# Expert mixture: gate weights repeated over the partitions by DMA through DRAM instead of by TensorE and VectorE

## The edit

The four spreads on TensorE and the four copies on VectorE in each step are gone. The turn adds the high and low parts of the gate weights in PSUM and leaves both halves of the tokens on separate partitions (`turn_summed`), ScalarE copies them as fp32 with the factor 0.5 (`place_summed`), and SyncE writes the 8 x 186 numbers of each half to DRAM, waits for that, and reads them back with a partition step of zero, four experts to a DMA, into `e_weights`, which now has two buffers of all eight experts. The gate is spread over two steps: logits of group i + 2 and operations 0 to 4 at the end of step i, operations 5 to 11 at the start of step i + 1, the turn at part 5 instead of 7, in a PSUM bank of its own (`GT`). The order of VectorE's work is changed accordingly. The selector matrix of 1024 fp16 columns is no longer loaded.

```diff
...
@@ -1007,8 +1007,9 @@
-    def __init__(self, k, phase, experts, weight_scale, softmax_first, weights, bias, rev):
+    def __init__(self, k, phase, experts, weight_scale, softmax_first, weights, bias, rev, summed=False):
         self.k, self.nc, self.E, self.by, self.soft = k, k.nc, experts, weight_scale, softmax_first
+        self.low_at = D if summed else experts
         self.w, self.bias, self.rev = weights, k.c(bias), k.c(rev)
@@ -1019,7 +1020,7 @@
         self.parts = k.sb(f"{phase}_parts", [T, GB, 128], F16)
-        self.wt = k.sb(f"{phase}_wt", [128, 2, N], F16)
+        self.wt = k.sb(f"{phase}_wt", [128, 2, N // 2]) if summed else k.sb(f"{phase}_wt", [128, 2, N], F16)
         (self.s_log, self.s_dve, self.s_act, self.s_pool, self.s_tr, self.s_wt, self.s_zero) = (
@@ -1157,7 +1158,7 @@
         pool.wait_ge(self.s_pool, at + 5)
-        v.tensor_tensor(self.parts[:, :, E:2 * E], self.dense[:, :, :], self.parts[:, :, 0:E], ALU.subtract).then_inc(self.s_pool, 1)
+        v.tensor_tensor(self.parts[:, :, self.low_at:self.low_at + E], self.dense[:, :, :], self.parts[:, :, 0:E], ALU.subtract).then_inc(self.s_pool, 1)
     def turn(self, pe, g, out):
@@ -1167,6 +1168,20 @@
         last.then_inc(self.s_tr, 1)
+    def turn_summed(self, pe, g, out):
+        pe.wait_ge(self.s_pool, self.POOLS * g + self.POOLS)
+        for j in range(2):
+            for m, part in enumerate(halves()):
+                for s, half in enumerate(halves()):
+                    last = self.nc.tensor.matmul(out[half, j * T:(j + 1) * T], self.parts[:, 2 * s + j, part],
+                                                 self.k.ch("identh")[0:T, 0:T], start=m == 0, stop=m == 1)
+        last.then_inc(self.s_tr, 1)
+    def place_summed(self, act, g, p, turned):
+        act.wait_ge(self.s_tr, g + 1)
+        self.nc.scalar.activation(self.wt[:, p, :], turned, ACT.Copy, scale=0.5).then_inc(self.s_wt, 1)
     def place(self, act, g, p, turned):
...
@@ -1187,27 +1202,48 @@
         n = k.norms["e"]
-        gate = Gate(k, "e", E0, WS0, False, (k.hi["g0w"], k.lo["g0w"]), "g0b", "rev0")
+        gate = Gate(k, "e", E0, WS0, False, (k.hi["g0w"], k.lo["g0w"]), "g0b", "rev0", summed=True)
         RING, AHEAD, PAIRS, HALF = 8, 4, E0 // 2, N // 2
...
         hid = k.sb("e_hidden", [128, RING, N])
-        ws = k.sb("e_weights", [128, 2, 2, HALF])
+        ws = k.sb("e_weights", [128, 2, E0, HALF])
         part = k.sb("e_weighed", [128, 2, HALF])
...
         yt = k.sb("e_yt", [128, 2, HALF + OVER])
-        HB, YB, WB, XB = 0, 4, 6, 7
+        HB, YB, GT, XB = 0, 4, 6, 7
         bank = k.bank
-        s_xt, s_h, s_g, s_wb, s_ws, s_y, s_part, s_acc, s_yt, s_ytr = (k.sem("e_" + x) for x in (
-            "x_columns", "hidden", "gelus", "weights_spread", "weights_copied", "chunks_added", "experts_weighed",
+        s_xt, s_h, s_g, s_put, s_y, s_part, s_acc, s_yt, s_ytr = (k.sem("e_" + x) for x in (
+            "x_columns", "hidden", "gelus", "weights_put", "chunks_added", "experts_weighed",
             "experts_added", "outputs_summed", "outputs_turned"))
+        s_got = [k.sem(f"e_weights_spread{h}") for h in range(2)]
         block = ctx.enter_context(nc.Block())
...
         b1, b2 = k.c("b1"), k.c("b2")
-        sel = k.ch("sel0").rearrange("p (e m) -> p e m", e=E0)
         def of_pair(b):
             return bank[b][:, 0:N].rearrange("p (e n) -> p e n", e=2)
+        @block.sync
+        def _(sp):
+            def steps(g, p):
+                sp.wait_ge(gate.s_wt, g + 1)
+                for h in range(2):
+                    wait(sp, s_got[h], 32 * g)
+                for s in range(2):
+                    sp.dma_start(scratch[p, s, :, :], gate.wt[s * D:s * D + E0, p, :]).then_inc(s_put, 16)
+                sp.wait_ge(s_put, 32 * g + 32)
+                wait(sp, s_part, E0 * (g - 1))
+                for h in range(2):
+                    for s in range(2):
+                        row = bass.AP(tensor=scratch.tensor, offset=((p * 2 + s) * E0 + h * PAIRS) * HALF,
+                                      ap=[[0, D], [1, PAIRS * HALF]])
+                        sp.dma_start(ws[s * D:(s + 1) * D, p, h * PAIRS:(h + 1) * PAIRS, :].rearrange("p e n -> p (e n)"),
+                                     row).then_inc(s_got[h], 16)
+            for g in range(NG):
+                steps(g, g % 2)
         @block.tensor
@@ -1225,19 +1261,6 @@
                 last.then_inc(s_h, 1)
-            def spread(g, p, j):
-                if not exists(g):
-                    return
-                if j == 0:
-                    pe.wait_ge(gate.s_wt, g + 1)
-                wait(pe, s_ws, PAIRS * g + j)
-                for e in range(2):
-                    for s in range(2):
-                        last = nc.tensor.matmul(of_pair(WB)[s * D:(s + 1) * D, e, :], sel[:, 2 * j + e, 0:D],
-                                                gate.wt[:, p, s * HALF:(s + 1) * HALF], start=True, stop=True)
-                last.then_inc(s_wb, 1)
             def second(g, c):
@@ -1257,11 +1280,9 @@
                 if exists(g + 2):
-                    pe.wait_ge(gate.s_dve, gate.OPS * (g + 2) + 1)
-                elif exists(g + 1):
-                    pe.wait_ge(gate.s_wt, g + 2)
+                    pe.wait_ge(s_xt, g + 3)
                 else:
-                    pe.wait_ge(n.added, g)
+                    wait(pe, n.added, g)
                 for b in range(2):
@@ -1271,30 +1292,21 @@
                 for e in range(E0):
-                    if e == 7 and exists(i + 1):
-                        if exists(i + 2):
-                            pe.wait_ge(s_xt, i + 3)
-                        else:
-                            pe.wait_ge(n.added, i)
-                        gate.turn(pe, i + 1, bank[XB])
+                    if e == 5 and exists(i + 1):
+                        gate.turn_summed(pe, i + 1, bank[GT])
                     for c in (2 * e + AHEAD, 2 * e + AHEAD + 1):
                         first(*((i, p, c) if c < CH else (i + 1, q, c - CH)))
-                    if e == 0 and exists(i + 1):
-                        pe.wait_ge(s_xt, i + 2)
-                        wait(pe, gate.s_wt, i + 1)
-                        gate.multiply(pe, i + 1, xt[:, q, :], bank[XB])
                     if e == 2:
...
                     if e == 5 and exists(i + 2):
-                        if isinstance(i, int) and i < 1 and exists(i + 1):
-                            pe.wait_ge(gate.s_dve, gate.OPS * (i + 1) + 1)
                         wait(pe, n.added, i)
                         n.turn_by_halves(pe, i + 2, p, bank[XB])
-                    if e % 2 == 0:
-                        spread(i, p, e // 2)
+                    if e == 7 and exists(i + 2):
+                        pe.wait_ge(s_xt, i + 3)
+                        wait(pe, gate.s_wt, i + 2)
+                        gate.multiply(pe, i + 2, xt[:, p, :], bank[GT])
                     second(i, 2 * e)
@@ -1316,7 +1328,7 @@
                     gelu(i if c < CH else i + 1, c % CH)
-                    if c == 10 and exists(i + 1):
+                    if c == 9 and exists(i + 1):
                         gate.tanh(act, i + 1)
@@ -1324,10 +1336,10 @@
                         nc.scalar.activation(columns_of(xt[:, p, 0:N]), k.columns(XB), ACT.Copy).then_inc(s_xt, 1)
-                    if c == 17 and exists(i + 1):
-                        wait(act, s_wb, PAIRS * i)
-                        gate.place(act, i + 1, q, k.columns(XB))
+                    if c == 13 and exists(i + 1):
+                        wait(act, s_put, 32 * i)
+                        gate.place_summed(act, i + 1, q, bank[GT][:, 0:HALF])
             pipeline(act, steps, -2, 2, NG - 4, unroll=2)
@@ -1347,19 +1359,11 @@
         def _(dve):
-            def copy_weights(g, j):
-                if not exists(g):
-                    return
-                dve.wait_ge(s_wb, PAIRS * g + j + 1)
-                wait(dve, s_part, E0 * g + 2 * j - 2)
-                nc.vector.tensor_copy(ws[:, j % 2, :, :], of_pair(WB)).then_inc(s_ws, 1)
-            def weigh(g, j):
+            def weigh(g, p, j):
                 if not exists(g):
...
                 dve.wait_ge(s_y, CH * g + 4 * j + 4)
-                dve.wait_ge(s_ws, PAIRS * g + j + 1)
+                dve.wait_ge(s_got[j // 2], 32 * g + 32)
                 if j == 0:
@@ -1368,7 +1372,7 @@
                     nc.vector.scalar_tensor_tensor((part if j else acc)[:, e, :], of_pair(YB + j % 2)[:, e, :],
-                                                   b2[:, 2 * j + e:2 * j + e + 1], ws[:, j % 2, e, :], ALU.add,
+                                                   b2[:, 2 * j + e:2 * j + e + 1], ws[:, p, 2 * j + e, :], ALU.add,
                                                    ALU.mult).then_inc(s_part, 1)
...
@@ -1401,32 +1405,26 @@
                 q = 1 - p
+                choose(i + 1, 5)
                 n.scale(dve, i + 2, p)
-                choose(i + 1, 0)
```

(40 more changed lines are left out.)

## What the kernel has to compute

```python
def _L0_ffn_ref(x, Wg, bg, W1, b1, W2, b2):
    TOP_K = 2
    E = W1.shape[0]                      # 8 experts, hidden width 256
    xf = x.reshape(-1, D)
    gate_logits = xf @ Wg + bg
    top_w, top_i = jax.lax.top_k(gate_logits, TOP_K)
    top_w = jax.nn.softmax(top_w, axis=-1)
    w_dense = jnp.sum(jax.nn.one_hot(top_i, E, dtype=xf.dtype) * top_w[..., None], axis=1)
    out = jnp.zeros_like(xf)
    for e in range(E):
        h = jax.nn.gelu(xf @ W1[e] + b1[e], approximate=False)
        out = out + w_dense[:, e:e + 1] * (h @ W2[e] + b2[e])
    return out.reshape(B, L, D)
...
    h = h + _L0_ffn_ref(_layernorm(h, axis=-1), L0_ffn_Wg, L0_ffn_bg, L0_ffn_W1, L0_ffn_b1, L0_ffn_W2, L0_ffn_b2)
```

## Where the time went without the edit

| what | value |
|---|---|
| three runs | 1097.06, 1101.84, 1102.12 us; median 1101.84 us |
| the profiled execution | 1099.62 us, its span 1096.7 us |
| busy over the span | PE 88%, DVE 85%, ACT 69%, POOL 45% |
| granted TensorE clock, mean over the span | 0.971 |
| from 500 to 550 us, within the expert mixture | PE 50.00, DVE 45.70, ACT 38.31, POOL 16.10 us busy of 50 us; granted clock 1.00 |
| chain that ended last | PE 11%, ACT 3%, issue 3%, DVE 1%, POOL 1% of the span |

### Profiler output for the unedited kernel

How to read it: one execution, slowest core, us unless ns; L and a number is a source line. 1 busy time by engine, 2 the same in 40 slices (tenths; PEclk the granted TensorE clock), 3 DMA queues, 4 the chain that set the end, 5 groups by cost and what they waited for, 6 DMA issues and landing times. The chain is left out here.

```text
span 1096.7 us, 40020 instructions
## 1 busy us (share of the span) xinstructions
PE 967.6 (88%) x12420; PEld 769.7 (70%) x12420; DVE 937.2 (85%) x3456; ACT 759.3 (69%) x1971; POOL 493.0 (45%) x949
## 2 busy tenths in 40 slices
PE   3699888888959999999999999977777699999997
PEld 1366665566647999999999999866666456666664
DVE  1888999899967999999999999879999788888884
ACT  1688888888947777777777777644444377777774
POOL 1656676667613333332332332245555444444542
PEclk9899999999978999999999999989999799999999
DMA  5700000000000000000000000000000000000000
GB/s 204 252 7 7 1 1 0 0 0 0 2 1 2 3 0 0 0 0 0 0 0 0 0 0 1 3 1 0 0 0 0 1 9 16 14 14 16 16 15 19
DMA packets 6724, 16.63 MB, mean 15 GB/s; under 512 B 2631, under 2 KB 5607, under 8 KB 5863
## 3 DMA queue, kind: packets, MB, share of 16 engines
q1 hardware_dynamic: 6080, 15.67, 4.3%
q10 hardware_dynamic: 576, 0.13, 0.1%
HBM read 12.22 MB, written 3.05 MB: 14 GB/s over the span
## 5 line engine op out<-in xcount | busy, mean ns | idle before, releaser
L1312 ACT ACTIVATE e_hidden<-bank,consts 128x372 f32<-128x372 f32 x512 | 262.2, 567 | 65.8 <-PE bank L1223 61.2
L1250 PE MATMUL bank<-e_hidden,consts 128*64 128x186 f32 x2048 | 213.2, 321 | 0.0
L1223 PE MATMUL bank<-e_xt,w_hi 128*64 128x372 f16 x1024 | 174.0, 323 | 0.0
L1223 PE MATMUL bank<-e_xt,w_lo 128*64 128x372 f16 x1024 | 173.6, 323 | 0.0
L1250 PEld LDWEIGHTS bank<-e_hidden,consts 128*64 128x64 f32 x2048 | 152.8, 137 | 1.3
L258 POOL TENSOR_TENSOR var_eps<-variances,eps 93x4 f32<-93x4 f32 x128 | 28.2, 220 | 238.2 <-DVE variances L246 230.6
L262 POOL TENSOR_TENSOR rstd<-var_eps,neghalf 93x4 f32<-93x4 f32 x128 | 129.0, 1008 | 10.0
L313 POOL TENSOR_TENSOR norm_parts<-normed,norm_parts 93x256 f16<-93x256 f32 x128 | 85.9, 671 | 56.3 <-DVE norm_parts L295 54.4
L220 DVE BATCH_NORM_STATS2 stats<-residual 93x6 f32 (+1 forms) x512 | 86.4, 209 | 19.4 <-DMA residual<-tokens 19.1
L862 POOL TENSOR_TENSOR a_kmask<-a_k,consts 128x752 f32<-128x752 f32 x64 | 91.4, 1447 | 3.6 <-ACT a_k L761 3.1
L1356 DVE COPY e_weights<-bank 128x372 f32<-128x372 f32 x128 | 69.3, 542 | 19.3 <-PE bank L1237 15.3
(11 more groups left out here) (224 smaller groups left out, 2802.5 us busy)
## 6 DMA issues: line engine op xcount, KB each, us to landing
pixels<-in_x SPq DMA_DIRECT2D x4, 1536.0 KB, 8.5
out<-residual SPq DMA_DIRECT2D x32, 93.0 KB
residual<-in_txt SPq DMA_DIRECT2D x2, 1232.0 KB
consts<-in_f SPq DMA_DIRECT2D x1, 2418.5 KB, 23.9
consts<-in_f SPq DMA_DIRECT2D x1, 500.5 KB, 3.7
residual<-tokens SPq DMA_DIRECT2D x12, 32.0 KB, 2.1
consts<-in_f SPq DMA_DIRECT2D x1, 376.0 KB, 14.4
residual<-tokens ACTq DMA_DIRECT2D x4, 32.0 KB, 2.9
```

The lines of the kernel that those rows point to most:

```text
L1223: last = nc.tensor.matmul(bank[HB + c % AHEAD][s * D:(s + 1) * D, 0:N], w[:, c * 128 + s * D:c * 128 + (s + 1) * D], xt[:, p, 0:N], start= ...
L1250: last = nc.tensor.matmul(of_pair(YB + j % 2)[s * D:(s + 1) * D, e, :], w2[:, c, :], hid[:, c % RING, s * HALF:(s + 1) * HALF], start=c % ...
L1312: nc.scalar.activation(hid[:, c % RING, :], bank[HB + c % AHEAD][:, 0:N], ACT.Gelu, bias=b1[:, c:c + 1], scale=1.0 / WS0).then_inc(s_g, 1)
```

## Forecast, written ahead of the run

TensorE was taken to bound the mixture at 11.77 us a step; the gate chain would limit the gain to 11.53 us, saving 7.5 us in all, plus perhaps 1 us from constants: 1093 us, range 1080 to 1107 us.

## Measured

Run time stayed within half a per cent, up by 0.5%.

Over 11 runs each, the changed kernel takes 1104.92 us in the median (1102.41 to 1109.99) and the kernel before 1099.47 us (1097.06 to 1102.36). The ratio is 1.005, 95% interval 1.0032 to 1.0068: about 5.5 us slower. The profiled executions have spans of 1103.1 and 1096.7 us, at mean granted clocks of 0.967 and 0.971; inside the expert mixture both show 1.00.

What follows compares the result with a forecast made beforehand.

Steps and rivals of the forecast that it cites:

- TensorE bounds the mixture before: Expert mixture of the kernel before: TensorE is never idle, its matmuls follow without a gap, and a step lasts 11.77 us.
- each of the four spreads of a step: TensorE in each mixture step: a spread costs 0.16 us, so removing four cuts its work by 0.64 us to 11.13 us.
- The turn at part 5 hangs on a chain from the step before: Gate's turn: TensorE reaches it 6.75 us into the step, but the chain makes it wait 0.4 us.
- The length of the ring: Gate chain from the last weighing through VectorE and GpSimd: turn starts near 7.15 us, step becomes about 11.53 us.
- start of the step to the last weighing on VectorE: VectorE at the step's start: weighing starts at 0.41 us in the old trace, operations 0 to 4 ahead add 0.1 us.
- last weighing to operation 11, the gate's last on VectorE: VectorE's gate chain: 7.43 us in the old trace, about 4.3 us after taking out copies, operations, an addition and idle time.
- operation 11, over GpSimd, to the turn: GpSimd's part of the gate chain, after VectorE's last gate operation: needs 2.33 us before the turn.
- turn to the end of the step: TensorE from the gate's turn to the end of the mixture step: forecast 4.38 us.
- return of VectorE's loop, mean of the two steps: VectorE's loop in the mixture: forecast 0; an idle 0.3 us in the trace was taken out of the chain.
- the 1 us that the smaller load of constants was perhaps to save: Load of constants: its smaller size saves perhaps 1 us, besides the 7.5 us from the steps.
- The weights come back from DRAM in time for the first weighing: DMAs through DRAM: weights land 3.9 us into the next step, first weighing comes at 4.2 us, a margin of 0.3 us.
- The way to the slower side: Mixture steps: DMA margin missing or longer chain behind the multiply; 0.5 us more makes 12.03 us, about 1109 us; slower 0.20.

## Looking back

### Why the prediction of 1093 us was wrong, step by step

**The cause of the outcome.** The change takes 0.62 us of TensorE's work out of each step of the expert mixture, and its new order of the gate puts a wait of 0.65 to 1.15 us in. The gate's turn (the TensorE matmuls that transpose the gate weights) moved from part 7 to part 5 of the eight parts of TensorE's step, while the chain that it needs now begins with the gate's multiply near the end of the step before, and passes through VectorE (the gate's operations 0 to 4, the last weighing of the experts' outputs, the sum, the fold of the two halves, operations 5 to 11, with the norm's work and the first weighing of the next step between them) and GpSimd. That is a ring: multiply, VectorE, GpSimd, turn, nearly three parts of TensorE's work, multiply. It takes 11.86 us, and 12.34 us when VectorE's loop returns to its start, in every second step; TensorE's own work is 11.18 us. Moving only the turn by one part, to part 6, and ScalarE's copy behind it, took the steps to 11.19 us and the kernel from 1104.9 to 1080.1 us.

**TensorE bounds the mixture before, and each of the four spreads of a step (matmuls that repeat a pair's gate weights over 64 partitions) costs it 0.16 us: right.** With the spreads and copies left out of the kernel before, and nothing else moved, its steps fell from 11.79 to 11.17 us, 0.62 where 0.64 was forecast, and its time from 1097.7 to 1079.7 us.

**The turn at part 5 hangs on a chain from the step before, which eats much of the gain: right, and the chain was the right one.** TensorE was free for the turn 6.76 us after the start of the step, where 6.75 was forecast.

**The length of the ring: this is the step that failed.** A turn at 7.15 us and a step of 11.53 us were forecast; measured are 7.41 and 11.86 us without VectorE's return, and 12.10 us in the mean. The terms, one by one:

| term, us | forecast | measured | off by |
|---|---|---|---|
| start of the step to the last weighing on VectorE | 0.5 | 0.68 | +0.18 |
| last weighing to operation 11, the gate's last on VectorE | 4.3 | 4.44 | +0.14 |
| operation 11, over GpSimd, to the turn | 2.33 | 2.29 | -0.04 |
| turn to the end of the step | 4.38 | 4.45 | +0.07 |
| return of VectorE's loop, mean of the two steps | 0 | 0.24 | +0.24 |
| step | 11.53 | 12.10 | +0.57 |

The rest of 0.02 us is rounding. The forecast gain of 0.24 us a step turned into a loss of about 0.3 us in the loops. The largest miss, the last row of terms, is a misreading of the trace: this line of the kernel before, from VectorE's timeline, has VectorE idle for 0.32 us with "issue" as the only cause, and the sum took that away as slack.

```profile
573.53 0.42 DVE L283 TENSOR_TENSOR normed<-centred,rstd 93x256 f32<-93x256 f32 x1 [0.32 <-issue]
```

It was the return of VectorE's loop, which comes in every second step and stays. In the kernel before it cost nothing, because TensorE never waited for that chain; on the ring it made every second step 0.48 us longer, 0.37 us of it between the fold and operation 5 (0.64 us instead of 0.27). That it sits there is shown by unrolling VectorE's loop by four: the irregular step then came once in four. The first row of terms is the small operations 0 to 4 ahead of the weighing: each starts 0.22 us after the last, then come 0.27 us to the weighing, so that it starts 0.27 us later in the step than the 0.41 us of the kernel before, where 0.1 us was put on them. The second row was summed too low as well: taken from the starts in the trace of the kernel before, with the collision told next left in, it comes to about 4.5 us (an estimate), near the 4.44 us measured. And the 1 us that the smaller load of constants was perhaps to save is shown by no run: the four profiles without the selector matrix reach the mixture 1.0 to 4.3 us later than the two with it.

Both orders have collisions in this chain. After the change `e_equal` took 0.67 us with GpSimd's subtraction for the norm running beside it (570.90 to 571.57 us), and 0.19 us alone at 567.65; it has two inputs in SBUF. The Trainium skill, "SBUF — State Buffer", section "Who interferes with whom", has VectorE and GpSimd share one port pair, which such a pair of operations takes in turn, the later one waiting; the trace agrees, as VectorE's operation ends 0.06 us behind GpSimd's. These 0.48 us lie on the ring. So do some 0.3 us more: GpSimd's last operation of the gate took 0.58 us beside VectorE's addition of the weighed outputs (574.18 to 574.71 us), where it took 0.24 us in the kernel before. There another GpSimd operation of the gate, `e_dense`, met that addition and took 0.70 us instead of 0.25, so that the way from operation 11 to the turn came out as forecast (2.29 us for 2.33) partly by luck. Removing either collision was not tried.

**The weights come back from DRAM in time for the first weighing: right.** With the reads cut to one of 64 partitions (the outputs are then weighed with old values), 0.48 instead of 15.00 MB in 240 us, the steps stayed at 11.86 and 12.35 us. The margin was wider than the 0.3 us of the forecast: the two reads that the first weighing needs are issued by 577.8 us and reads land 3.1 to 3.7 us after their issue, so by 581.5 us; that weighing starts at 584.27 us.

**The way to the slower side was named.** The forecast gave it two forms, DMAs that come too late or a longer chain behind the multiply, at 0.5 us more in each step. The second came, at 0.57 us more. The price put on it, 1109 us, was not far from 1104.9. Of the difference, 2.4 us is the start of the count: the kernel before was taken at 1101.8 us, the median of three runs, and took 1099.5 over eleven. The six steps at the end of the mixture, which are written out behind the loops, work the other way from the loops: they took 2.37 us less than before, 1.56 of it in the last two; why is not worked out here. The fault lies in the weight: a margin of 0.24 us a step against the old step, at the end of a sum over some twenty small operations, did not bear a chance of 0.58 for faster.

### What to carry to other kernels

When work is taken off the engine that bounds a loop, look for the ring that goes through the other engines and returns to it; where it is longer than that engine's own work, its length and not the busy time sets the step. Here it was 11.86 and 12.34 us against 11.18. A part is 1.26 us of TensorE's time, the wait was 0.65 to 1.15 us, and one part's delay of the turn turned a loss of 5 us into a gain of 18. Sum such a ring with the gaps between instructions and with each engine's loop return, and where the sum comes within half a microsecond of the step, put the consumer (here the turn) one slot later if what follows it has slack.

### What the runs showed of the hardware that was not expected

VectorE's loop return costs 0.3 us of idle "issue" time with a body of two steps, and 3.4 to 3.7 us with a body of four, where the instruction queue moves 0.20 MB in 240 us instead of 0.02, two packets of 8 KB within each of the five waits: twelve times the price for twice the body. Behind TensorE's idle time of 2.6 to 2.9 us at each return its granted clock was at half, 1.2 GHz, for 3 to 7 us, so that the whole step took 17.2 to 18.7 us instead of 12.3 and the kernel 1133.4 us. The waits of 0.65 to 1.15 us in every step of the changed kernel left the clock at 1.00. And 15.00 MB of DMA traffic in 240 us, 23% of the sixteen engines' time, left no mark on the steps: with and without it they agree within 0.02 us.
